# The normalisation of the probabilities on GpSimd instead of VectorE, in a two-layer gated cross-attention block

**Profiler page.** The page is one execution under the profiler, slowest core; times in us unless marked ns, Lnnn a source line. Parts: engine busy times, 40 slices in busy tenths (PEclk is TensorE's granted clock), DMA queues, the critical chain, the costliest instruction groups (busy, mean ns, idle before and its releaser), DMA issues.

```text
span 752.0 us, 14820 instructions
## 1 busy us (share of the span) xinstructions
PE 637.4 (85%) x4350; PEld 571.0 (76%) x4350; DVE 530.4 (71%) x1667; ACT 496.4 (66%) x1560; POOL 305.4 (41%) x826
## 2 busy tenths in 40 slices
PE   0678999999999999999999966799999874299990
PEld 0677898998988988989989955577777673299990
DVE  4799999999999999999998896664464674000012
ACT  4599998998999998989989977332222561122220
POOL 2654754755646547547535530840010143300004
PEclk9979999999999999999999989699999997599995
DMA  8661000000000000000003120740000650430004
GB/s 276 168 197 37 1 3 0 0 0 0 0 0 0 0 0 0 0 0 0 0 2 113 44 93 8 304 167 0 1 1 1 238 210 1 126 121 18 20 17 120
DMA packets 16265, 42.99 MB, mean 57 GB/s; under 512 B 2128, under 2 KB 9424, under 8 KB 13792
## 3 DMA queue, kind: packets, MB, share of 16 engines
q1 hardware_dynamic: 14880, 38.29, 14.6%
q0 software_dynamic: 1344, 4.20, 2.5%
HBM read 39.86 MB, written 4.72 MB: 59 GB/s over the span
## 4 chain that ended last, share of the span: by engine, by line
DVE 30%; PE 29%; ACT 20%; POOL 9%; issue 8%; DMA 3%; DVEq 0%; POOLq 0%; SPq 0%; ACTq 0%
PE PS L1277 7%; DVE st L818 7%; DVE nrm L825 6%; ACT prob L519 6%; PE PS L1416 5%; PE PS L1295 5%; PE PS L1427 5%; POOL sm L422 3%; ACT cy L559 3%; DVE nmax L812 2%; ACT KT L535 2%; ACT raw L512 2%; ACT QT L527 2%; DMA stage<-wqkv 1%; PE PS L1286 1%
## 5 line engine op out<-in xcount | busy, mean ns | idle before, releaser
L1159 PE MATMUL PS<-WL,XQ 128*128 128x256 f32 (+1 forms) x512 | 129.6, 294 | 16.9 <-DVE CT L797 10.7
L408 POOL TENSOR_TENSOR sm<-st 128x6 f32<-128x6 f32 (+3 forms) x76 | 17.9, 235 | 288.5 <-DVE st L818 147.2
L1159 PE MATMUL PS<-WH,XQ 128*128 128x256 f32 (+1 forms) x512 | 123.3, 283 | 0.0
L1159 PEld LDWEIGHTS PS<-WL,XQ 128*128 128x128 f32 x512 | 99.9, 195 | 20.9 <-DVE CT L797 13.0
L519 ACT ACTIVATE prob<-PS,nmax 128x128 f32<-128x128 f32 x256 | 92.1, 392 | 23.9 <-DVE nmax L812 23.7
L422 POOL TENSOR_TENSOR sm<-sm,consts 128x6 f32<-128x6 f32 (+3 forms) x76 | 99.6, 1310 | 5.9
L1159 PEld LDWEIGHTS PS<-WH,XQ 128*128 128x128 f32 x512 | 100.4, 196 | 0.0
L825 DVE TENSOR_SCALAR nrm<-raw,sm 128x128 f32<-128x128 f32 x320 | 87.9, 341 | 6.9 <-POOL sm L422 5.4
L1187 PE MATMUL PS<-KT,QT 128*128 128x128 f32 x512 | 71.0, 282 | 14.9 <-ACT prob L519 13.7
L818 DVE BATCH_NORM_STATS2 st<-raw 128x6 f32<-128x128 f32 x384 | 79.9, 275 | 3.3 <-ACT V L513 3.3
L559 ACT ACTIVATE cy<-PS,rsm 128x128 bf16<-128x128 f32 x256 | 78.5, 462 | 4.5 <-PE PS L1201 4.5
(11 more groups left out here) (195 smaller groups left out, 1573.9 us busy)
## 6 DMA issues: line engine op xcount, KB each, us to landing
WI<-wiwo SPq DMA_DIRECT2D x8, 1024.0 KB, 8.3
WO<-wiwo SPq DMA_DIRECT2D x8, 1024.0 KB, 10.8
stage<-wqkv SPq DMA_DIRECT2D x16, 384.0 KB, 4.6
W<-w SPq DMA_DIRECT2D x3, 1408.0 KB, 7.3
WX<-wkvx SPq DMA_DIRECT2D x8, 256.0 KB, 4.3
WP<-wproj POOLq DMA_DIRECT2D x4, 512.0 KB, 7.4
ein<-zeros SPq DMA_DIRECT2D x16, 80.0 KB, 1.8
eout<-EO SPq DMA_DIRECT2D x8, 160.0 KB, 2.0
```

What stands on the lines that cost most here:

```text
L1159: mm(pP[:, bank, a:a + w1 - w0], XQ[:, t, k], W[:, g, k, w0:w1], start=(k == 0 and W is WL), stop=(k == KD - 1 and W is WH))
```

**Timings so far.**

- time, median of 3: 753.59 us (753.47 to 754.3)
- the profiled execution's span: 752.0 us
- TensorE busy: 637.4 us (85%)
- TensorE weight loads: 571.0 us (76%)
- VectorE busy: 530.4 us (71%)
- ScalarE busy: 496.4 us (66%)
- GpSimd busy: 305.4 us (41%)

**Computes.**

```python
def _gqa(q, k, v):
    scale = 1.0 / np.sqrt(q.shape[-1])
    scores = jnp.einsum('bsghd,btgd->bghst', q, k) * scale
    p = jax.nn.softmax(scores, axis=-1)
    return jnp.einsum('bghst,btgd->bsghd', p, v)
...
q = _ln(_fp8_linear_pertensor(ln_out, wq, wq_scale, q_in_scale), qln_w, qln_b)   # per head of 128
k = _ln(...); v = ...; qx = _ln(...); kx, vx from the context
core = _gqa(q, k, v); xout = _gqa(qx, kx, vx)
cat = jnp.concatenate([core, xout], axis=-1)
x = x + jnp.tanh(g_xattn[0]) * einsum(fp8(cat / proj_smooth), wproj) * scales
```

**Patch.**

`probs_norm` moves from VectorE's instruction stream to GpSimd's. VectorE did it after the reciprocal sums and `out_finish`, ahead of the head norm; GpSimd does it as the last of each step, behind `heads` and, in steps 0 and 1 of a batch, behind `batch_rstd`. Operands, waits and semaphores stay as they are.

```diff
@@ gpsimd
+            def probs_norm(u, g):
+                pool.wait_ge(rinv_done, u + 1)
+                nc.gpsimd.tensor_tensor(prob[:, g % 2], prob[:, g % 2],
+                                        rinv[:, g % 2].unsqueeze(2).broadcast_to([P, 4, P]), ALU.mult)\
+                    .then_inc(pn_done, 1)
...
                     heads(at[0], at[1] % 2)
                 if kind < 2 and g < 2:
                     batch_rstd(b + 1, g)
+                mx = unit(b, g, LAG_EXP, kind)
+                if mx:
+                    probs_norm(mx[0], mx[1])
@@ vector
-            def probs_norm(u, g):
-                dve.wait_ge(rinv_done, u + 1)
-                nc.vector.tensor_tensor(prob[:, g % 2], prob[:, g % 2],
-                                        rinv[:, g % 2].unsqueeze(2).broadcast_to([P, 4, P]), ALU.mult)\
-                    .then_inc(pn_done, 1)
...
                 if co:
                     out_finish(co[0], co[1])
-                if mx:
-                    probs_norm(mx[0], mx[1])
                 if hd:
                     head_norm(hd[0], hd[1])
```

**Predicted.** It took TensorE's nearly full occupation and the head norm's wait for GpSimd's power to bound the gain. From 753.6 us, minus 9 for VectorE's relief, plus 14 for TensorE's stalls, it reached about 758 us, range 743 to 774.

**After the run.** The kernel now needs 6.2% more time.

The changed kernel takes 801.42 us, median of 4 runs (800.5 to 804.01), against 753.94 us before in the same comparison: a ratio of 1.0619, 95% interval 1.0593 to 1.0646. It is 47 us slower, above the upper end of the forecast range.

The account below looks back on a forecast made before the run.

Parts of the forecast that it names:

- the forecast range: For the whole kernel: 743 to 774 us in 8 of 10 cases, around a predicted 758 us.
- The direction: For the whole kernel: slower, chance 0.60, against faster 0.30 and same 0.10.
- lateness: In steps 0 and 1 of every batch, GpSimd's multiply comes about 2.4 us later still; TensorE stalls, 14 us in all.
- About 9 us come back from VectorE's relief.: In the attention loop, taking a 0.69 us multiply per unit off VectorE, 44 us over 64 units, wins about 9 us.
- the forecast's ceiling: In the attention loop, TensorE would be full after 1.94 us in 50, limiting the gain to 15 us.
- the sum: For the whole kernel: 753.6 - 9 + 14, about 758 us.
- GpSimd's multiply takes about 1.3 us, from a subtraction of the same shape.: In a plain unit, the product lands at about 255.05 us instead of 253.69, using up the slack before TensorE's transpose.
- Behind the layer norm's statistics the product comes late, and TensorE stalls 2 us per batch, 14 us in all.: In two units of every batch, the late multiply delays TensorE's transpose and next projection; about 2 us over seven batches.
- the second of the two multiplies: Behind the layer norm's statistics, it pushes GpSimd's head statistics back some 2 us, after 1.2 us at the first.

**Why the prediction was wrong.**

The change made the kernel 47 us slower (801.42 us against 753.94, ratio 1.0619), and the main cause is that GpSimd's multiply and VectorE's head norm ran at the same time. The head norm (VectorE's five `tensor_scalar` operations of a unit) grew from 1.37 to 2.09 us in six units of eight, 0.72 us, more than the 0.69 us multiply that left VectorE. And it grew at a place where nothing hides it: VectorE's statistics, GpSimd's chain of small operations, VectorE's head norm follow each other in a closed loop, of 5.79 us per plain unit before and 6.50 after. A unit is one step of a batch, and a plain one has no layer norm's or scaling work in it. A multiply of as many elements added on GpSimd that nobody waited for, 1.40 us long, with VectorE's own kept, gave 2.10 us and 6.52 us and a kernel of 810.77 us; with the moved multiply held back until the head norm was done the head norm was 1.37 us again, and the kernel took 783.35 us. Of the 43.1 us by which the loop grew, from its first head norm to its last, 15.7 stand in the two steps that the late product (the normalised probabilities) delays, in the six batches between the first and the last; 26.7 stand in the other steps of these six and in the last batch, where the head norm grew.

Point by point:

- **The direction** (slower) was right, and so was the reason given, lateness, as a second cause.
- **"About 9 us come back from VectorE's relief."** The size of the relief by itself was right: with the multiply on no engine the kernel took 748.47 us, ratio 0.9894, about 8 us less, and the plain units did not shorten, since the head norm waits for GpSimd's power. (The loop was put at about 380 us; its head norms run over 409, which moves the forecast's ceiling from 15 to 16 us.) Part of it also came back with the change: the unit that was 0.6 us shorter with the multiply on no engine grew by 0.12 us where five others grew by 0.71 to 0.73. But the sum stopped there, and this is the step that failed: it had no term for what the moved operation does to its neighbours on VectorE. It took the two engines as independent; in a plain unit the 0.69 us taken off VectorE were worth nothing, and 0.72 us were lost on the loop.
- **"GpSimd's multiply takes about 1.3 us, from a subtraction of the same shape."** It took 1.12 us beside the head norm and 1.04 behind it. This made the forecast slower, and was small.
- **"Behind the layer norm's statistics the product comes late, and TensorE stalls 2 us per batch, 14 us in all."** The mechanism was there, and its size was too small. In the change the steps behind the two late products took 2.64 us more per batch. By itself lateness cost more. With VectorE's multiply kept, and its product only released by GpSimd at that place after an equally long operation that moves hardly any data, the kernel took 779.85 us: 24 us more than the kernel before in the same comparison, not 14. One reason is visible: after TensorE had stood still for 2.91 us there, its granted clock was 0.50 over the next 6 us, and its four transposes took 1.12 us instead of 0.60, so its stall went on as slower matmuls. How much of the missing 10 us that makes was not measured. The forecast also let the second of the two multiplies push GpSimd's head statistics back by some 2 us; the first pushed them by 1.0 us, and before the second head statistics GpSimd was idle for 0.90 us, waiting for VectorE's statistics, which waited for TensorE's late projection by way of ScalarE.
- **The range**, 743 to 774 us, had no room for the cause that was not in the sum.

The sharing could have been read before. In the kernel before, VectorE's scaling with two inputs ran for 1.21 us, and a GpSimd operation on six elements that takes 0.20 us in a plain unit took 1.26 us beside it:

```profile
257.55 1.21 DVE L778 TENSOR_TENSOR qy<-lnT,rsc 128x1024 bf16<-128x1024 f32 x1
257.56 1.26 POOL L420 TENSOR_TENSOR sm<-sm,consts 128x6 f32<-128x6 f32 x1
```

The Trainium skill, page "SBUF — State Buffer", section "Who interferes with whom", says that VectorE and GpSimd share one pair of ports as an exclusive lock: an instruction of VectorE that runs in a two-port mode, as `tensor_scalar` can when its operands meet the mode's conditions, contends with GpSimd; so does one that has two SBUF inputs, against an instruction of GpSimd that reads SBUF; and whichever issues first keeps the pair for its whole length. The traces agree for the multiply: in the changed kernel it ended at 277.91, and the head norm's second operation, begun at 276.94, let the third start only at 277.92, while the statistics, with one input, kept 1.25 us beside the multiply. They do not agree that every GpSimd instruction holds the pair for its whole length: a power on 128x4 elements in SBUF, 1.04 us long and started 0.16 us after the head norm, left the head norm at 1.37 us. The traces show which pairs collide and for how long, not in which mode VectorE ran.

What stays open is how exactly the 47 us divide. Each experiment gives another share. The two kernels with a late product and no contention stood 24 and 27 us above the kernel before in the same comparison; with contention in all eight units and TensorE's longest wait cut from 3.0 to 1.1 us, by the multiply put ahead of the layer norm's statistics, it took 795.53 us, 39 above. So putting the multiply ahead won 9 us. For the contention an estimate from these distances is 21 to 31 us: 47.5 less the 26.6 of the kernel whose multiply waits for the head norm, or 47.5 less the 24.4 of lateness alone, plus the 8.3 of relief. The effects overlap, and no kernel was tried in which GpSimd does the multiply with neither of them.

**What to carry to other kernels.**

Before moving an operation from VectorE to GpSimd, look at what VectorE will do in those microseconds: if it is a `tensor_scalar` (2.09 us instead of 1.37 here) or an operation with two SBUF inputs (it held a GpSimd operation of 0.20 us for 1.26), count the overlap as lost on one of the two engines, and ask whether that one lies on the chain. Look for a GpSimd or VectorE operation with two lengths in the trace; it points at the pairs that collide. And an engine's idle time is room only if it lies where the operation must stand: GpSimd was idle for 20 us of 50 here, and yet behind the head norm an operation of 1.04 us fitted and one of 1.30 us did not.

**What the runs showed of the hardware.**

- One of the five 128x128 f32 `tensor_scalar` operations was held until GpSimd's multiply ended, 1.07 us at most instead of 0.34; the rest ran at their own pace. In a step where the multiply came later it met VectorE's rounding instead: a `tensor_scalar` on 128x512 bf16 took 0.71 us instead of 0.28. VectorE's `bn_stats` (six in 1.25 us) beside GpSimd's 1.04 us multiply were not slowed. GpSimd's power on 128x4 elements, 1.04 us long, did not slow the head norm (342 ns).
- GpSimd's f32 multiply of 128x512 took 1.04 to 1.26 us, mean 1.12. The Trainium skill, page "GPSIMD Engine Reference", section "Elementwise — side-by-side cycle accounting", has about 2.6 cycles per element for two inputs; at the 1.2 GHz it uses there, 512 elements are an estimated 1.11 us, and the trace agrees.
- TensorE's granted clock was 1.00 as a mean of 250 to 300 us before, and 0.56 in the 3 us behind a 3.04 us stand-still after. In the kernel with the late release it was 0.50 over 6 us behind one of 2.91 us.
